# Keys of all tokens and the first four query heads as seven block products in place of eight

### What is the reference?

```python
B, T, C = (2, 2048, 2048)
N_HEAD = 16; N_KV = 4; GROUP = N_HEAD // N_KV; HS = C // N_HEAD
...
x = x + _layernorm(_L0_attn_ref(_layernorm(x, axis=-1), Wq, Wk, Wv, Wo), axis=-1)
x = x + _layernorm(_L0_ffn_ref(_layernorm(x, axis=-1), w_gate_up, w_down), axis=-1)
...
# _L0_attn_ref
q = (x @ Wq.T).reshape(b, t, N_HEAD, HS).transpose(0, 2, 1, 3)
k = (x @ Wk.T).reshape(b, t, N_KV, HS).transpose(0, 2, 1, 3)
v = (x @ Wv.T).reshape(b, t, N_KV, HS).transpose(0, 2, 1, 3)
att = softmax(where(mask, q @ k.T * scale, -inf))
y = (att @ v) @ Wo.T
# _L0_ffn_ref
gate, up = jnp.split(h @ w_gate_up.T, 2, axis=-1)
out = (silu(gate) * up) @ w_down.T
```

### What does the change do?

A pair of heads (256 outputs) times a pair of token blocks (1024 tokens) was 2 x 2 outputs by 2 halves of the 2048 features: eight block products of 8 matmuls. Now it is seven block products of 8 matmuls. There are six such groups (`HX`): two pairs of key heads on own tokens, two pairs of query heads on own tokens, two pairs of key heads on the other tokens. VectorE makes five forms (sums and differences) of the tokens, three into buffers and two in place for the other tokens, and five sums and differences of the weights of each pair, the last two in place. ScalarE and VectorE carry sums of products from one PSUM bank to the next (`h_seed` and the second seed), and TensorE accumulates on them. The query heads 0 to 3 go to a buffer `q0` of their own. The copies for the edge tiles (`mixtures`), made after all keys before, now stand between the last groups, and the loads of query and output weights have new buffers, waits and order.

```diff
-K1 += [("k", m, y) for y in range(4) for m in range(4)]
-K1 += [("q", h, ts) for h in range(4) for ts in range(2)]
+HX = [("k", 0, 0), ("k", 1, 0), ("q", 0, 0), ("q", 1, 0), ("k", 0, 1), ("k", 1, 1)]
+NHX = len(HX)
...
         g.wait_ge(p_k1, I1["t", 15, 1] + 1)
         for h in range(8):
             load_wq(h)
-        for c in range(8, 16):
+        g.dma_start(out=wob[11].ap(), in_=wo[11, :, :]).then_inc(d_wo, 16)
+        g.wait_ge(k_m6, NHX)
+        for c in (0, 1, 2, 3, 4, 8, 9, 10):
+            g.dma_start(out=wob[c].ap(), in_=wo[c, :, :]).then_inc(d_wo, 16)
+        g.wait_ge(kv_11, NHX)
+        g.wait_ge(kv_22, NHX)
+        for c in (14, 15):
             g.dma_start(out=wob[c].ap(), in_=wo[c, :, :]).then_inc(d_wo, 16)
         for h in range(8, 12):
             load_wq(h)
...
+        def h_product(b, weights, at, moving, first):
+            for c in range(8):
+                mm = t.matmul(bank(b), weights.ap()[:, at + c * 128:at + (c + 1) * 128], moving(c),
+                              start=(first and c == 0), stop=(c == 7), skip_group_check=True)
+            return mm
+
+        def h43(x):
...
+            if x < 2:
+                t.wait_ge(a_k1, 43 if x == 0 else 46)
             else:
+                t.wait_ge(ka_b2, x - 1)
+                t.wait_ge(ka_b1, x - 1)
+            t.wait_ge(kv_f, 6 if oth else 1)
+            h_product(b2, w, at + 3072, lambda c: h_form(e4, c), True).then_inc(k_m4, 1)
+            t.wait_ge(kv_f, 7 if oth else 2)
+            h_product(b1, w, at, lambda c: h_form(e3, c), True).then_inc(k_m3, 1)
+
+        def h1p(x):
+            t.wait_ge(kv_f, 8 if HX[x][2] else 3)
+            t.wait_ge(kv_p1, min(x, 3) + 1)
+            t.wait_ge(kv_seed, x + 1)
+            h_product(HB[x % 2][2], sums_of(x)[0], 0, lambda c: h_form(e1, c), False).then_inc(k_m1, 1)
+
+        def h5276(x):
...
+            t.wait_ge(kv_p52, min(x, 3) + 1)
+            h_product(b1, sums_of(x)[1], 0, lambda c: h_raw(x, 1, 1, c), False).then_inc(k_m5, 1)
+            h_product(b2, sums_of(x)[1], 1024, lambda c: h_raw(x, 0, 0, c), False).then_inc(k_m2, 1)
+            t.wait_ge(kv_p76, min(x, 3) + 1)
+            t.wait_ge(ka_c, x + 1)
+            t.wait_ge(kv_f, 9 if oth else 4)
+            h_product(b4, w, at + 1024, lambda c: h_raw(x, 1, 0, c) if oth else h_form(e7, c),
+                      False).then_inc(k_m7, 1)
+            t.wait_ge(kv_f, 10 if oth else 5)
+            h_product(b3, w, at + 2048, lambda c: h_raw(x, 0, 1, c) if oth else h_form(e6, c),
+                      False).then_inc(k_m6, 1)
+
+        h43(0)
+        h43(1)
+        h1p(0)
+        for x in range(1, NHX):
+            if x > 1:
+                h43(x)
+            h5276(x - 1)
+            h1p(x)
+        h5276(NHX - 1)
...
             if g == 0:
-                if kv == 0:
-                    t.wait_ge(a_k1, NK1 if s >= 4 else NK1 - 1)
-                else:
+                if i == 0:
+                    t.wait_ge(kv_22, 4)
+                    t.wait_ge(kv_11, 4)
+                    t.wait_ge(ka_b1, NHX)
+                    t.wait_ge(ka_b2, NHX)
+                    t.wait_ge(ka_b3, 3)
+                    t.wait_ge(ka_b4, 3)
...
+            elif m0 == 0 and c == 0:
+                t.wait_ge(ka_b4, 4)
...
+            if i == 1:
+                t.wait_ge(ka_b3, 4)
...
-        v.wait_ge(p_k1, I1["k", 3, 3] + 1)
-        v.wait_ge(a_k1, I1["v", 15, 0] + 1)
-        for i in range(4):
-            mixtures(i)
...
+        v.wait_ge(v_h1t, 16)
+        v.wait_ge(a_k1, I1["t", 7, 1] + 1)
+        token_forms(h1own, 4)
+        token_forms(h1own, 3)
+        token_forms(h1own, 1)
+        v.wait_ge(p_k1, NK1)
+        sum_p1(0)
+        sum_p52(0)
+        sum_p76(0)
+        h_seed(0)
+        token_forms(h1own, 7)
+        token_forms(h1own, 6)
+        for x in range(1, NHX):
+            if x < 4:
+                sum_p1(x)
+            h_seed(x)
+            if x < 4:
+                sum_p52(x)
+                sum_p76(x)
+            if x == 3:
+                v.wait_ge(a_k1, I1["t", 15, 1] + 1)
+                token_forms(h1oth, 4)
+                token_forms(h1oth, 3)
+            h_finish(x - 1)
+            if x == 3:
+                v.wait_ge(k_m1, 4)
+                token_forms(h1oth, 1)
+                v.wait_ge(kv_f, 8)
+            elif x == 4:
+                token_forms(h1oth, 7)
+                token_forms(h1oth, 6)
+                v.wait_ge(k_m6, 4)
+                v.wait_ge(a_k1, NK1)
+                mixtures(0)
+                mixtures(1)
+            elif x == 5:
+                mixtures(2)
+                mixtures(3)
+        h_finish(NHX - 1)
```

More of the change, by code:

```diff
@@ L125, with k_groups @@
 K1.append(("v", 15, 0))
-K1 += [("k", m, y) for y in range(4) for m in range(4)]
-K1 += [("q", h, ts) for h in range(4) for ts in range(2)]
 I1 = {e: i for i, e in enumerate(K1)}
+HX = [("k", 0, 0), ("k", 1, 0), ("q", 0, 0), ("q", 1, 0), ("k", 0, 1), ("k", 1, 1)]
+NHX = len(HX)
+OWN = 4
+def k_groups(n):
+    return sum(1 for e in HX[:n] if e[0] == "k")
 SERIAL = 2
@@ L229, in build_nc @@
     vt = A("vt", [128, 8192], BF16, R4 + 20480)
-    wqr = [A(f"wqr{i}", [128, 2048], BF16, R5 + 4096 * i) for i in range(4)]
+    e4 = A("e4", [128, 4096], F16, R6)
+    e3 = A("e3", [128, 4096], F16, R6 + 8192)
+    e1 = A("e1", [128, 4096], F16, R6 + 16384)
+    e6 = A("e6", [128, 4096], F16, R2)
+    e7 = A("e7", [128, 4096], F16, R2 + 8192)
+    q0 = A("q0", [128, 4096], BF16, R2 + 16384)
+    tcb = A("tcb", [128, 512], F32, R2 + 24576)
+    c12b = A("c12b", [128, 512], F32, R2 + 26624)
+    c21b = A("c21b", [128, 512], F32, R2 + 28672)
+    ksum = [A(f"ksum{i}", [128, 1024], BF16, R3 + 6144 * i) for i in range(2)]
+    krow = [A(f"krow{i}", [128, 2048], BF16, R3 + 6144 * i + 2048) for i in range(2)]
+    qrow = A("qrow", [128, 2048], BF16, R3 + 12288)
+    qsum = A("qsum", [128, 1024], BF16, R2 + 30720)
+    wqp = [A(f"wqp{i}", [128, 4096], BF16, R5 + 8192 * i) for i in range(2)]
     qyh = A("qyh", [128, 16384], BF16, R3)
     wob = [A(f"wob{c}", [128, 2048], BF16,
[L234 to L237, removed]
+             R0 + 4096 * c if c < 5 else R5 + 4096 * (c - 5) if c < 8
+             else R0 + 20480 + 4096 * (c - 8) if c < 11 else R2 + 4096 * (c - 8)) for c in range(16)]
+    v_far = A("v_far", [128, 2048], BF16, R2)
+    v_low = A("v_low", [128, 2048], BF16, R2 + 4096)
+    v_high = A("v_high", [128, 2048], BF16, R2 + 8192)
     pt = [A(f"pt{i}", [128, 4608], BF16, R6 + 9216 * i) for i in range(2)]
@@ L291, in ring, with wq_ring @@
         return wpair[n % NRING // 2].ap()[:, 2048 * (n % 2):2048 * (n % 2 + 1)]
+    def wq_ring(i):
+        return wqp[i // 2].ap()[:, 2048 * (i % 2):2048 * (i % 2 + 1)]
     def bank(b):
@@ L305, in banks_of, with head_pair, sums_of @@
         return DB[0:4] if x % 2 else DB[4:8]
+    HB = [(1, 2, 0, 3), (4, 5, 7, 6)]
+    def head_pair(x):
+        kind, i, _ = HX[x]
+        return (wkb, 8192, 4096 * i) if kind == "k" else (wqp[i], 4096, 0)
+    def sums_of(x):
+        kind, i, _ = HX[x]
+        return (ksum[i], krow[i]) if kind == "k" else (qsum, qrow)
     def S(name):
@@ L328, in build_nc @@
     p_k1, p_s, p_y, p_z, p_c = S("p_k1"), S("p_s"), S("p_y"), S("p_z"), S("p_c")
+    k_m4, k_m3, k_m1, k_m5, k_m2, k_m7, k_m6 = (S("k_m4"), S("k_m3"), S("k_m1"), S("k_m5"), S("k_m2"), S("k_m7"),
+                                                S("k_m6"))
+    ka_t, ka_c, ka_s1, ka_s2 = S("ka_t"), S("ka_c"), S("ka_s1"), S("ka_s2")
+    ka_b1, ka_b2, ka_b3, ka_b4 = S("ka_b1"), S("ka_b2"), S("ka_b3"), S("ka_b4")
+    kv_f, kv_p1, kv_p52, kv_p76, kv_seed = S("kv_f"), S("kv_p1"), S("kv_p52"), S("kv_p76"), S("kv_seed")
+    kv_11, kv_22 = S("kv_11"), S("kv_22")
     p_g, p_u, p_w, p_o = S("p_g"), S("p_u"), S("p_w"), S("p_o")
@@ L340, in wq_used @@
         if h < 4:
-            return p_k1, I1["q", h, 1] + 1
+            return k_m6, 3 + h // 2
         return p_c, 8 * (h // 4 - 1) + 4 + h % 4 + 1
@@ L416, in load_wq @@
                 g.wait_ge(*wq_used(h - 4))
-            g.dma_start(out=wqr[h % 4].ap(), in_=wq[h, :, :]).then_inc(d_wq[h % 4], 16)
+            g.dma_start(out=wq_ring(h % 4), in_=wq[h, :, :]).then_inc(d_wq[h % 4], 16)
         g.wait_ge(p_k1, I1["t", 15, 1] + 1)
@@ L425, in gpsimd_program @@
             load_wq(h)
-        g.wait_ge(p_k1, I1["k", 3, 3] + 1)
-        for c in range(5):
+        g.wait_ge(p_s, KS["a", LAST[7]] + 1)
+        for c in (12, 13):
             g.dma_start(out=wob[c].ap(), in_=wo[c, :, :]).then_inc(d_wo, 16)
@@ L474, in tensor_program @@
                                      h1t[x % 2].ap()[:, (y * 8 + c) * 128:(y * 8 + c + 1) * 128], ident.ap())
-            elif kind == "v":
+            else:
                 t.wait_ge(a_k1, I1["t", x, 1] + 1)
@@ L499, in tensor_program, with h_raw, h_form @@
-            mm.then_inc(p_k1, 1)
+            mm.then_inc(p_k1, 1)
+        def h_raw(x, k_half, ts, c):
```

(182 more changed lines are left out.)

### What did one profiled run look like?

One profiled execution on the slowest core, in us unless ns is written; L12 is line 12 of the kernel. 1 busy time (PEld: TensorE's weight loads), 2 busy tenths in 40 slices (PEclk: granted clock), 3 DMA queues, 4 the chain that ended last, 5 costly groups with the idle time before them and its releaser, 6 DMA issues.

```text
span 1692.7 us, 24310 instructions; the slowest of 8 cores (1687.6 to 1692.7 us)
## 1 busy us (share of the span) xinstructions
PE 1647.3 (97%) x7896; PEld 756.4 (45%) x7896; DVE 1004.8 (59%) x1464; ACT 571.9 (34%) x926; POOL 123.9 (7%) x238
## 2 busy tenths in 40 slices
PE   4999999999999999999999999999999999999997
PEld 1544444444444444444444444444444444444443
DVE  4911255546764676577567657656856775655357
ACT  1632577866642222222222222122222212222014
POOL 0000110000010001100110100010001000000000
PEclk9999999999999999999999999999999999999999
DMA  8840764123486444554543554355264527454964
GB/s 220 252 80 1 115 102 74 27 59 100 115 201 123 85 75 76 106 93 75 100 79 71 101 99 85 66 101 99 54 118 79 99 51 125 75 100 76 220 166 162
DMA packets 42601, 173.74 MB, mean 103 GB/s; under 512 B 4848, under 2 KB 4976, under 8 KB 37488
## 3 DMA queue, kind: packets, MB, share of 16 engines
q0 software_dynamic: 33408, 121.65, 41.3%
q1 hardware_dynamic: 9072, 50.53, 8.9%
HBM read 277.02 MB, written 16.78 MB: 174 GB/s over the span
## 4 chain that ended last, share of the span: by engine, by line
PE 87%; DVE 5%; DMA 3%; issue 2%; ACT 2%; DVEq 0%; POOL 0%; ACTq 0%; POOLq 0%; SPq 0%
PE ps L656 41%; PE ps L664 17%; PE ps L592 5%; PE ps L581 5%; PE ps L788 3%; PE ps L490 3%; PE ps L481 3%; PE ps L626 2%; PE ps L558 2%; PE ps L529 2%; PE ps L496 2%; DMA wpair<-wd_pe 1%; DMA xt<-x_tiles 1%; DVE out_tm L1208 1%; DVE bn L839 1%
## 5 line engine op out<-in xcount | busy, mean ns | idle before, releaser
L656 PE MATMUL ps<-h,wpair 128*128 128x512 f16 x976 | 220.6, 379 | 0.0
L656 PE MATMUL ps<-f,wpair 128*128 128x512 f16 x976 | 220.6, 379 | 0.0
L656 PE MATMUL ps<-h,wrow 128*128 128x512 f16 x976 | 220.6, 379 | 0.0
L988 DVE TENSOR_TENSOR wrow<-wpair 128x2048 bf16<-128x2048 bf16 x61 | 74.6, 1223 | 127.0 <-PE ps L656 127.0
L1062 DVE TENSOR_TENSOR ps<-tgb,ps 128x512 f32<-128x512 f32 x109 | 75.6, 693 | 120.7 <-PE ps L656 77.8
L656 PEld LDWEIGHTS ps<-h,wpair 128*128 128x128 bf16 x976 | 95.5, 98 | 115.2
L656 PEld LDWEIGHTS ps<-f,wpair 128*128 128x128 bf16 x976 | 95.5, 98 | 115.2
L656 PEld LDWEIGHTS ps<-h,wrow 128*128 128x128 bf16 x976 | 95.0, 98 | 114.7 <-issue 0.3
L1359 ACT COPY ps<-ps 128x512 f32<-128x512 f32 x109 | 62.2, 571 | 243.4 <-PE ps L664 177.1
L450 POOL DMA_DIRECT2D wpair<-wgu_pe x128 | 68.4, 544 | 828.3 <-PE ps L656 356.5
L592 PE MATMUL ps<-wob,qyh 128*128 128x512 bf16 x512 | 119.1, 379 | 1.0 <-DVE qyh L924 1.0
(11 more groups left out here) (134 smaller groups left out, 2032.6 us busy)
## 6 DMA issues: line engine op xcount, KB each, us to landing
wpair<-wgu_pe POOLq DMA_DIRECT2D x128, 512.0 KB, 7.6
wpair<-wd_pe POOLq DMA_DIRECT2D x64, 512.0 KB, 7.0
xt<-x_tiles SPq DMA_DIRECT2D x15, 1024.0 KB, 8.0
wqr<-wq_pe POOLq DMA_DIRECT2D x16, 512.0 KB, 5.7
wob<-wo_t POOLq DMA_DIRECT2D x16, 512.0 KB, 16.6
xo<-x_tiles SPq DMA_DIRECT2D x8, 1024.0 KB, 8.1
x2s<-row SPq DMA_DIRECT2D x8, 1024.0 KB, 10.7
x2r<-x2s SPq DMA_DIRECT2D x8, 1024.0 KB, 28.3
```

What stands on the lines that cost most here:

```text
L656: mm = t.matmul(bk, weights[:, c * 128:(c + 1) * 128], moving(c), start=(first and c == 0), stop=(c == 7), skip_group_check=True)
L988: v.tensor_tensor(wrow.ap(), p.ap()[:, 1024:3072], _ap(p, 0, [[4096, 128], [3072, 2], [1, 1024]]), ALU.add).then_inc(v_p52, 1)
```

### How fast was the old version?

| | |
|---|---|
| time, median of 3 runs | 1699.23 us (1695.45 to 2036.31) |
| the profiled execution's own time | 1694.27 us |
| its span on the slowest core | 1692.7 us |
| spans of the 8 cores | 1687.6 to 1692.7 us |
| TensorE matmuls busy | 1647.3 us (97%), 7896 |
| VectorE busy | 1004.8 us (59%), 1464 |
| ScalarE busy | 571.9 us (34%), 926 |
| granted TensorE clock, mean by core | 0.993 to 0.999 |

### What happened to the run time?

About level: a run takes 0.46% less time than it did.

| | before | changed |
|---|---|---|
| time, median of 6 runs | 1695.36 us | 1688.02 us (1686.23 to 1690.18) |
| spans of the 8 cores in the profiled execution | 1687.6 to 1692.7 us | 1679.3 to 1688.6 us |
| TensorE matmuls | 7896 | 7848 |

The ratio is 0.9954, with a 95% interval of 0.9940 to 0.9968: 7.8 us less, between 5.4 and 10.2 us (the two medians lie 7.3 us apart). The kernel before has a few executions in which the cores of one die are disturbed (2036.31 us is one); the ratio leaves such executions out.

The account below looks back on a forecast made before the run. TensorE was taken to bound the kernel where the change acts: -10.4 us for 48 matmuls and +1 us for the hand-over give -9.4 us, so from about 1696.5 us it predicted 1687 us, range 1680 to 1696 us.

Parts of the forecast that it names:

- TensorE bounds this stage, and 48 matmuls of 0.216 us are 10.4 us.: Key and query products, 104.87 to 187.76 us: 336 matmuls replace 384, all on TensorE's gapless path, saving 10.4 us.
- The work added on VectorE hides behind TensorE.: In each group, VectorE's usual 5.3 us fits TensorE's 12.1 us; added work costs time only where TensorE waits for it.
- Every form comes over 2 us ahead of its product, even in the fullest group.: Fourth group: VectorE has 12.2 us against 12.1 us, yet each form still comes over 2 us ahead of its product.
- The hand-over to attention costs about 1 us.: Last blocks must leave PSUM before their banks are used again, a finish and a copy: about 1 us shows.
- The sum is -10.4 + 1 = -9.4 us.: Whole kernel: 10.4 us saved by fewer matmuls, 1 us lost at the hand-over to attention, net -9.4 us.
- The strongest way to the other side: Hand-overs between three engines 2.5 us late in six groups: 15 us against 10.4 us won, about 1702 us; no own chance given.

Follow-up runs that it names:

- that series: Series of the four experiments on one chip, beside the kernel before: changed kernel unaltered 1686.92 us against 1695.82 us, ratio 0.9945.
- the first series: Changed kernel measured against the kernel before, median of 6 runs: 1688.02 us against 1695.36 us, ratio 0.9954.
- the second: Changed kernel again with nothing altered, timed and traced beside the experiments: 1686.92 us against 1695.82 us for the kernel before, ratio 0.9945.
- the first trace: Profiled execution of the changed kernel in its first measurement, median 1688.02 us; last scores to span end 1233.4 us, mean of 8 cores, against 1231.6 us before.

### Why was the prediction right?

The main cause of the measured outcome, 7.8 us less (interval 5.4 to 10.2 us), is that TensorE does 48 matmuls fewer in a stage in which it was never idle. The kernel before, with just 48 matmuls left out of the same products and nothing else changed, took 9.9 us less. The changed kernel with 48 matmuls put back, one product of each group done twice, took 10.7 us more than the changed kernel and, at 1697.61 us, about what the kernel before took in that series, 1695.82 us.

- *TensorE bounds this stage, and 48 matmuls of 0.216 us are 10.4 us.* Right. 384 matmuls took 82.88 us and, with 48 left out of the kernel before, 336 took 72.52 us. The Trainium skill, page "VectorE: DVE Perf Modes", section "The TRN2 errata", states for TensorE a cost of 6 cycles and one for each column at 2.4 GHz, which is 216 ns for 512 columns. The trace agrees: 82.88 us / 384 = 0.216 us, at a granted clock of 1.00 (2.4 GHz).
- *The work added on VectorE hides behind TensorE.* Right in its bulk: VectorE's busy time grew by 47 us in the whole kernel, and TensorE lost about 1 us for all of it (0.54 and 0.48 us, below). The sizes that were used, 2.28 us for a token form, 1.22 us for a row of sums, 0.69 us for a seed or a finish, are what the new instructions took. The same page of the Trainium skill, section "Side-by-side", gives 1224 ns for 2048 elements of 16 bits at two results per cycle; the trace agrees, 1.22 us.
- *Every form comes over 2 us ahead of its product, even in the fullest group.* This step missed. Of the forms of the other tokens the first came just too late for its product and the second clearly so. TensorE's timeline in the fifth group (start, length, what):

```profile
143.41 1.89 PE L547 MATMUL ps<-e,qsum 128*128 128x512 f16 x8
145.21 1.89 PE L547 MATMUL ps<-e,wkb 128*128 128x512 f16 x8
147.41 1.89 PE L547 MATMUL ps<-e,wkb 128*128 128x512 f16 x8 [0.32 <-DVE e L997]
```

  The products on the two forms started 1.80 and 2.20 us after the ones before them, where 8 matmuls take 1.73 us, so 0.54 us were lost. The prediction added up VectorE's work and left out that VectorE takes its steps in order. Ahead of the forms stood differences of weights that write a buffer the first query pair's products still read, and they waited 2.76 us for it. VectorE's busy time in windows of one group each (window; length; busy time and instructions; granted clock, DMA share, GB/s) shows that it had room, one window earlier:

```profile
128.20:140.30 12.10, 2.86 (x5) 1.00 0.01 1
140.30:152.90 12.60, 10.95 (x9) 1.00 0.56 82
```

  With the forms moved ahead of those differences and nothing else changed, TensorE's wait was gone, and from the first key product to the last attention scores it took 345.6 us in place of 346.1 us.
- *The hand-over to attention costs about 1 us.* Right in kind, too large in size: from the last of the new matmuls a finish of 0.71 us and a copy of 0.59 us run before the second score step, and most of it is hidden behind the first score step and 4 matmuls of the next queries:

```profile
177.27 1.02 PE L694 MATMUL ps<-h1own,wqp 128*128 128x512 f16 x4
178.61 0.38 PE L627 MATMUL ps<-q,kf 128*128 128x512 bf16 x1 [0.32 <-ACT kf L1472]
```

  The second score step starts at 178.61 us, where these matmuls end at 177.27 + 4 x 0.216 = 178.13 us: 0.48 us.
- *The sum is -10.4 + 1 = -9.4 us.* That it comes out so close is luck in part: a late form that the prediction put at nothing cost 0.54 us, and the hand-over cost 0.48 us where it had 1 us. 10.36 - 0.54 - 0.48 = 9.3 us, and the distance from the first key product to the last scores fell by 9.1 us on core 0 and by 8.9 to 9.2 us on the 8 cores. The other 0.2 us lie behind the second score step (from there to the last scores core 0 takes 271.0 us before and 271.2 us after) and were not followed up. The medians lie 7.3 us apart in the first series and 8.9 us in the second; between these and 9.1 us lies what executions differ by. The network's part was 1.8 us longer than before in the first trace and about as long as before in the second.
- *The strongest way to the other side was that hand-overs come late in every group, 15 us in all.* They did so in one group, and once at the end. The predicted 1687 us stands beside 1688.02 us, and part of that closeness is the starting point: the prediction went out from 1696.5 us, and the kernel before has a median of 1695.36 us over all its executions. The predicted range, 1680 to 1696 us, holds that median too, so the time alone puts the mechanism to no test; the traces and the two experiments with 48 matmuls do.

### What carries over to other kernels?

Where TensorE has no gap, a scheme that saves matmuls is worth their number times the time of one (48 x 0.216 us here), and the extra work on other engines is free as long as each step is ready in time (47 us on VectorE cost about 1 us here). To check that, don't add up busy times per group: go through the other engine's list of steps, with the wait that each one has, and ask whether a step that is needed soon stands behind one that must wait for a buffer. Here such a wait was mended by swapping two steps, with no new buffer. And compare stages between two fixed points on the same core (here the first key product and the last scores): the eight cores of one execution agreed within 0.3 us there, where whole executions of the changed kernel differed by up to 4 us.

### What was not expected of the hardware?

TensorE's granted clock in the first 50 us reads differently on cores of one execution, while their matmuls are equally slow. In the kernel before, core 1's and then core 0's window from 25 to 50 us (window; length; busy time and instructions of PE, PEld, DVE, ACT, POOL; clock; DMA share; GB/s):

```profile
25.00:50.00 25.00, 16.52 (x107) 8.96 (x107) 21.46 (x35) 11.01 (x21) 0.00 (x0) 0.72 0.90 305
```

```profile
25.00:50.00 25.00, 16.09 (x92) 8.05 (x93) 19.10 (x30) 8.90 (x18) 0.00 (x0) 1.00 0.91 310
```

Read in windows of 3 us, core 1's clock is 0.50 (1.2 GHz) from 23 to 38 us and 1.00 (2.4 GHz) from 41 us on, and core 0's is 1.00 from 20 to 44 us. But 16 value matmuls of 128x512 there (shortest, median and longest duration in ns, first to last start), core 1 and then core 0, are as slow on both:

```profile
L481 PE MATMUL ps<-wvb,h1own x16: 379/631/631, 33.3 to 39.2; 128*128 128x512 bf16 x16
```

```profile
L481 PE MATMUL ps<-wvb,h1own x16: 379/631/631, 35.5 to 41.7; 128*128 128x512 bf16 x16
```

From start to start that is 0.39 us on core 1 and 0.41 us on core 0, where the key products take 0.216 us. So a granted clock that reads 1.00 in a short stretch is to be checked by what one matmul takes there. It also fits that the mean clocks of 0.993 and 0.998 say nothing of the span: the slow windows that the record shows on core 1 alone are worth an estimated 0.28 x 25 + 0.07 x 25 = 9 us of 1688, or 0.005, and core 1 ends after 1688.2 us, core 0 after 1692.3 us.
